# Order of VectorE's operations in the GraphSAGE layers of a four-block graph network

**Profiler page.** The page is one execution under the profiler, slowest core; times in us unless marked ns, Lnnn a source line. Parts: engine busy times, 40 slices in busy tenths (PEclk is TensorE's granted clock), DMA queues, the critical chain, the costliest instruction groups (busy, mean ns, idle before and its releaser), DMA issues.

```text
span 5062.9 us, 54139 instructions
## 1 busy us (share of the span) xinstructions
PE 3992.9 (79%) x11433; PEld 1896.2 (37%) x11433; DVE 3144.8 (62%) x4618; ACT 2668.3 (53%) x3962; POOL 2488.1 (49%) x2768
## 2 busy tenths in 40 slices
PE   4888888898777877776988879978887788788631
PEld 2434434443333333333434434434443334344431
DVE  3766766666777777765767767755565555555431
ACT  2666666666566665663545556644444444455300
POOL 5243243334777666306746746444414343177376
PEclk9999999999999989998999999999999899899865
DMA  4211111111222323218956635433323333144431
GB/s 57 49 58 47 52 56 46 56 46 42 73 73 67 78 53 77 72 33 112 159 100 160 156 103 157 146 82 91 103 80 87 81 104 95 51 108 110 133 103 43
DMA packets 615025, 430.46 MB, mean 85 GB/s; under 512 B 429039, under 2 KB 431769, under 8 KB 614839
## 3 DMA queue, kind: packets, MB, share of 16 engines
q1 hardware_dynamic: 462409, 360.73, 24.0%
q0 software_dynamic: 76800, 64.99, 8.0%
q10 hardware_dynamic: 75650, 3.08, 1.6%
HBM read 252.17 MB, written 180.01 MB: 85 GB/s over the span
## 4 chain that ended last, share of the span: by engine, by line
PE 56%; issue 13%; DVE 11%; POOL 9%; ACT 8%; SPq 1%; DMA 1%; ACTq 0%; POOLq 0%; DVEq 0%
PE PA L492 22%; PE PB L483 13%; PE PB L492 7%; POOL rows L1635 5%; PE PA L516 4%; POOL out L1707 3%; PE PA L462 2%; DVE R L1038 2%; PE PA L469 1%; PE PB L477 1%; ACT R L719 1%; ACT L710 1%; ACT R L721 1%; DVE Z L987 1%; ACT R L730 1%
## 5 line engine op out<-in xcount | busy, mean ns | idle before, releaser
L1635 POOL DMA_INDIRECT rows<-table,gi x1000 | 980.0, 980 | 383.0 <-issue 280.7
L483 PE MATMUL PB<-R,mean_block 128*128 128x512 f32 x1726 | 896.7, 635 | 128.4 <-ACT R L719 112.7
L719 ACT ACTIVATE R<-PA,bcent 128x512 f32<-128x512 f32 x863 | 582.1, 687 | 683.8 <-PE PA L492 668.1
L721 ACT ACTIVATE R<-PB,eps 128x512 f32<-128x512 f32 x863 | 593.2, 687 | 331.5 <-PE PB L483 331.5
L1635 POOL DMA_INDIRECT rows<-in_x,gi x600 | 596.4, 994 | 212.6 <-issue 170.7
L987 DVE SCALAR_TENSOR_TENSOR X<-PA,bcent,R 128x512 f32<-128x512 f32 x419 | 312.4, 750 | 561.4 <-ACT R L721 550.5
L492 PE MATMUL PA<-Y,wcentred 128*128 128x512 f32 x888 | 480.1, 642 | 116.3 <-DVE Y L1030 104.0
L483 PEld LDWEIGHTS PB<-R,mean_block 128*128 128x128 f32 x1726 | 291.3, 196 | 720.5 <-issue 544.6
L1038 DVE SCALAR_TENSOR_TENSOR R<-PA,bias,R 128x512 f32<-128x512 f32 x296 | 220.9, 750 | 498.3 <-PE PA L516 291.2
L987 DVE SCALAR_TENSOR_TENSOR Z<-PA,bcent,R 128x512 f32<-128x512 f32 x444 | 331.1, 746 | 286.4 <-ACT R L721 285.8
L1587 POOL COPY gi<-src_slot 128x8 int32 (+1 forms) x125 | 28.9, 232 | 803.3 <-PE PA L469 342.8
(11 more groups left out here) (248 smaller groups left out, 7025.1 us busy)
## 6 DMA issues: line engine op xcount, KB each, us to landing
SAME<-same_d SPq DMA_DIRECT2D x175, 256.5 KB
table<-rows_o SPq DMA_DIRECT2D x150, 256.0 KB
table<-rows_o SPq DMA_DIRECT2D x300, 128.0 KB
X<-state SPq DMA_DIRECT2D x150, 256.0 KB
DEG<-inv_degree_d SPq DMA_DIRECT2D x100, 256.0 KB
rows<-in_x SPq DMA_DIRECT2D x98, 256.0 KB, 4.0
out<-rows_o SPq DMA_DIRECT2D x98, 256.0 KB, 2.8
state<-X SPq DMA_DIRECT2D x75, 256.0 KB
```

Of the source, the lines that this page charges most:

```text
L483: mm(PB[b][:, :], mean_block[:, :], R[b][:, :], start=True, stop=True)\
L719: lambda b: fn(R[b][:, :], PA[b][:, :], ACT.Square, bias=bcent[:, c:c + 1]))
L721: lambda b: fn(R[b][:, :], PB[b][:, :], ACT.Abs_reciprocal_sqrt, bias=eps[:, :]))
L1635: g.indirect_dma_start(to[b][:, c * D:c * D + D], None, from_, column_of(gi[b], 8 * k + j))\
```

**Old kernel.**

| | before |
|---|---|
| time, median of 3 runs | 5076.3 us (5075.84 to 5077.25) |
| the profiled execution's own time | 5064.72 us |
| its span | 5062.9 us |
| TensorE (PE) busy | 3992.9 us, 79% |
| VectorE (DVE) busy | 3144.8 us, 62% |
| ScalarE (ACT) busy | 2668.3 us, 53% |
| GpSimd (POOL) busy | 2488.1 us, 49% |
| chain that ended last, by engine | PE 56%, issue 13%, DVE 11%, POOL 9%, ACT 8% |
| norm into Z (L987) | 444 times, mean 746 ns |
| scale (L1019) | 444 times, mean 571 ns |

**Reference program.**

```python
for i in range(3):
    residual = x @ w_res + b_res if i == 0 else x
    agg = segment_sum(x[src], dst, N) * inv_deg
    h = agg @ w_l[i] + b_l[i] + x @ w_r[i]
    h = relu(layer_norm(h) * gamma[i] + beta[i])
    x = h + residual
y = x @ w_fc + b_fc
```

**Patch.** In a pair, VectorE runs the norm for both tiles, then the scale for both, and so on, instead of all steps of tile 0 and then all of tile 1. The operations, their operands and their semaphores are the same; a single tile at a phase's end has the order it had.

```diff
             def sage_layer(ph, t, bs, i):
-                for b in bs:
-                    norm_of(ph, t, [b], 1 + i, Z)
+                norm_of(ph, t, bs, 1 + i, Z)
+                for b in bs:
                     wait(dve, ph, f"normed{1 + i}", t, b)
                     v.tensor_scalar(Z[b][:, :], Z[b][:, :], bcol[f"g{i}"], bcol[f"be{i}"], ALU.mult, ALU.add)\
                         .then_inc(sem_of(ph, "scaled_norm"), per(ph))
-
-                    wait(dve, ph, f"scaled_norm{i}", t, b)
-                    if i == 0:
+                if i == 0:
+                    for b in bs:
+                        wait(dve, ph, f"scaled_norm{i}", t, b)
                         v.tensor_scalar(Z[b][:, :], Z[b][:, :], 0.0, bcol["bres"], ALU.max, ALU.add)\
                             .then_inc(sem_of(ph, "relu"), per(ph))
+                    for b in bs:
                         wait(dve, ph, "relu", t, b)
                         wait(dve, ph, "residual_mm", t, b)
-                        op = v.tensor_tensor(Y[b][:, :], PB[b][:, :], Z[b][:, :], ALU.add)
-                    else:
-                        op = v.scalar_tensor_tensor(Y[b][:, :], Z[b][:, :], 0.0, Y[b][:, :], ALU.max, ALU.add)
-                    op.then_inc(sem_of(ph, "added"), per(ph))
+                        v.tensor_tensor(Y[b][:, :], PB[b][:, :], Z[b][:, :], ALU.add)\
+                            .then_inc(sem_of(ph, "added"), per(ph))
+                else:
+                    for b in bs:
+                        wait(dve, ph, f"scaled_norm{i}", t, b)
+                        v.scalar_tensor_tensor(Y[b][:, :], Z[b][:, :], 0.0, Y[b][:, :], ALU.max, ALU.add)\
+                            .then_inc(sem_of(ph, "added"), per(ph))
```

**Estimate beforehand.** TensorE was taken to bound most of the kernel (79% busy, 56% of the chain), with VectorE close behind in GraphSAGE rounds. Of VectorE's 110 us saving only 14 us would count, giving 5062 us, range 5035 to 5085.

**Effect.** Run time stayed within half a per cent, up by 0.31%.

The change made the kernel slower: the median is 5093.8 us against 5074.3 us for the kernel before, 22 executions each, ratio 1.0031, 95% interval 1.0021 to 1.0041. The forecast of 5062 us lay on the other side and its range ended at 5085 us. The times after lie in two groups, 7 executions at 5069.8 to 5078.0 us with a mean granted clock of 0.912 to 0.916, and 15 at 5092.1 to 5100.4 us with 0.908 to 0.911. The profiled execution is of the second group: span 5094.7 us and clock 0.908, against 5062.9 us and 0.915 before.

A forecast was written before the change was run, and what follows sets the result against it.

The forecast's parts named there:

- VectorE's saving: VectorE's queue: independent handovers save about 0.13 us at each of four, 0.5 of a pair's 4.0 us, some 110 us.
- That little of it lies on the path: GraphSAGE rounds: tile 1's sum, ending when TensorE is already at the pair's transpositions, would end about 0.5 us sooner.
- Tile 0's delay: GraphSAGE pair: tile 0's sum, ending 1.5 us before its use, would come about 0.9 us later and still fit.
- the 14 us that were forecast: Starved pairs: VectorE's shorter backlog saves 0.5 us in about 28 pairs, so 14 us.
- The step that failed: Where TensorE starves on sums: tile 0's product starts later, tile 1's follows at once, one layer ends nearly unchanged.
- starved layers of the forecast: Layers where TensorE waits on VectorE's sums, 104 us in 55 waits.
- The counter-case: Second root 0.9 us after first: tile 0's sum over 1 us late, 33 us lost, 5109 us; slower by over 0.2%: 0.16.

**Why the prediction was wrong.**

**The main cause.** The new order moves TensorE's waits, and with them the moment at which the loops of the phases d5 and d6a are entered; in these loops TensorE then runs more of its matmuls at half its clock. In the two profiled executions d5 and d6a took 593.9 and 304.5 us instead of 581.0 and 296.8. That is 20.6 of the 31.8 us, and TensorE's busy time in them grew by 20.9 us at the same matmuls; the granted clock was 0.90 and 0.95 instead of 0.92 and 0.97, and TensorE's idle time was the same within 0.3 us.

- *The order in these loops isn't needed for it.* With the new order only in the node batches that close each phase, where the node chain runs almost alone, the loops of d5 and d6a kept the old order, and the two phases took 586.9 and 304.9 us. That kernel took 5091.0 us against 5066.7 us, ratio 1.0045 (1.0030 to 1.0060). With the new order only inside the two loops d5 took 580.9 us as before and d6a 304.5, and the ratio was 1.0007 (0.9996 to 1.0017).
- *A shift is enough.* With the old order everywhere and one pause of 1.03 us on VectorE in the batch that closes d4, the two phases took 587.6 and 304.7 us, and the kernel lost 0.23% (0.14 to 0.33). With a pause twice as long they took 581.0 and 297.1 us, as before, and the kernel lost 0.11% (0.02 to 0.20).

The changes to the order don't add up: closing batches alone 1.0045, all the rest alone 1.0026, both together 1.0031. That fits a cost that is paid once, whichever shift brings it on. It also fits that the times after lie in two groups about 20 us apart, with a higher granted clock in the lower group, whose 7 executions lie where the kernel before does; the profile after is of the upper group, and there is none of the lower.

**The rest of the 31.8 us.** D4's closing batch took 47.4 us instead of 42.8: TensorE waited 2.6 us longer there, as tile 0's sum comes later (gaps of 2.44 and 3.21 us instead of 0.93 and 1.99), and its matmuls took 2.0 us longer. D5's closing batch took 2.7 us more, which the 12.9 us of d5 include. Up to the end of d4's loop the kernel had fallen 8.6 us behind, and no run shows how much of that is the order's: four kernels with the old order up to there lay between 1.0 us ahead and 5.1 us behind. The last phase, d6b, was 1.4 us shorter.

**VectorE's saving was right in kind, too large in size.** The forecast was 0.13 us for each of four handovers and 0.5 us for a pair, 110 us in all. A pair went from 4.01 to 3.72 us, and VectorE's busy time fell by 74.9 us. The second norm can't follow the first at once, since ScalarE's second root comes later: two norms take 1.61 us at 0.75 us each, and VectorE's waits for that root before these norms rose from 285.8 to 377.1 us.

**That little of it lies on the path was right.** In the full part of the src phase TensorE went at its own pace. The products of two successive rounds of one stream were 8.36 us apart and are now 8.24 (751.13 to 759.37). Tile 0's delay fitted there, as forecast. The one gain that stands out is in the loop of d0, 806.9 us instead of 809.7 (807.4 in the kernel with the old order in its closing batches, 808.4 to 809.6 in kernels with the old order there), a small part of the 14 us that were forecast. Src and d0 together took 6.1 us less, but that can't be put down to the order: a kernel with the old order up to there was 6.2 us earlier than the kernel before at d1's first matmul, and another 5.4 us later.

**A lead didn't last.** In d1 TensorE, by then 8 us ahead of the kernel before, stood still for the gathers that GpSimd issues, where there was no wait before:

```profile
2455.76 1.11 PE L469 MATMUL PA<-ident,rows 128*128 128x128 f32 x4 [7.01 <-DMA rows<-table,gi]
```

**The step that failed** is the one on the layers in which TensorE starves, and the sum built on it: tile 0's product starts later, tile 1's follows at once, "so one layer ends nearly where it did", and only a gain of 14 us is left. At a constant clock the first half holds: in d3's closing batch two successive first norms were 7.32 us apart before (3308.17 to 3315.49) and are 7.29 us apart after (3313.95 to 3321.24). But the sum took the time of every matmul as fixed; a change of TensorE's clock stood in it at nothing, without a reason. It measured 20.9 us in d5 and d6a, which are not starved layers of the forecast at all but loops that come behind them. In a starved layer it shows too: in d4's closing batch the time from the last layer's first product to the averages went from 3.94 to 6.60 us, as the granted clock over these products was 0.53 instead of 1.00. The total of the waits hardly moved (104.0 to 117.9 us), so it gave no sign of this.

**The counter-case had the right side and the wrong mechanism.** The forecast's way to a slower kernel, 5109 us, had tile 0's sum over 1 us late (measured in d4's closing batch: 1.2 us more gap) and priced the delay alone, 0.3 us in half of the pairs, 33 us. In the loop of d0, where 22 of the 37 waits lie, the delay cost nothing on balance, and in d4's closing batch it cost 2.6 us of waiting over two layers; the larger part of the loss is the clock in d5 and d6a, which the counter-case didn't have. Its right side is luck.

**What stays open.** Of the two courses of d5 and d6a, this much shows in the traces' record of the granted clock: in each of the eight traces the clock changes at evenly spaced moments, and where these lie against the kernel's start differs from trace to trace. Of 65 gaps of about 2.70 us ahead of the averages that began at full clock, 27 were followed by half clock; all 27 begin within one stretch between two such moments, and only 1 of the other 38 does. That fits executions of one and the same kernel taking either course; which course an execution without a profile took isn't known. D3's closing batch took 45.2 us after the change, but with the old order there 42.6 or 42.7 us in two kernels and 45.2 us in four others, so these 2.5 us can't be put down to the order. What the order would be worth at an even clock wasn't tried.

**What to carry to other kernels.**

Before putting down a change of half a per cent to its mechanism, compare the granted clock and TensorE's busy time at an equal count of matmuls, phase by phase and not in total, and time the old kernel with an idle pause of 1 us: here that alone cost 0.23%. A difference between two traces needs the spread of kernels that are equal in that stretch beside it; here such kernels lay up to 6 us to either side of the kernel before after its first 2300 us.

Making VectorE's queue cheaper brought little, since TensorE didn't wait for it in most pairs. Where TensorE is starved, look at each gap and not only at their sum: longer gaps cost time in d4's closing batch and none on balance in d0's loop. The mix that this seems to suggest, the new order everywhere but in the closing batches, was measured, and was 0.26% slower than the old order.

**What the runs showed of the hardware.**

- An idle pause of 1.03 us on VectorE went with a kernel 0.23% slower (0.14 to 0.33; 5071.8 to 5084.2 us), one of twice the length with 0.11% (0.02 to 0.20; 5075.0 us). In the profiled executions the shorter one cost 14.5 us in two later phases and the longer one nothing there.
- The same four matmuls behind the same gap of 2.70 us took 1.96 us in two kernels and 3.75 us in two others.
- An independent operation on VectorE starts about 0.1 us ahead of the recorded end of the one before (two scales of 0.55 us in 0.99), a dependent one 0.03 to 0.04 us behind it.
